# A variance job of eight small products cut into four parts at four steps in a row

### What is the reference?

```python
x_flat = x.reshape(B, Cc, N).transpose(0, 2, 1)          # 16 x 1024 x 128
mu = jnp.mean(x, axis=-1, keepdims=True)
var = jnp.var(x, axis=-1, keepdims=True)
x_norm = (x - mu) * jax.lax.rsqrt(var + eps) * g + b
qkv = x_norm @ qkv_w.T                                     # 8 heads of 16
attn = softmax(q @ k^T * scale);  out = attn @ v;  out = out @ proj_w.T + proj_b + x_flat
```

### What does the change do?

The variance job at step 8 becomes four jobs at steps 6, 7, 8 and 9. Each computes two chunks into a ring bank of its own and is moved to two columns of `var8` by VectorE. Parts 0 and 1 wait for the first half of the squares alone. GpSimd's power waits for the move of part 3. All other jobs keep their steps.

```diff
-    [(2, "center0", "next"), (4, "center1", "next"), (8, "var", "next"), (12, "rstd0", "next"), (14, "rstd1", "next"),
+    [(2, "center0", "next"), (4, "center1", "next"), (6, "var0", "next"), (7, "var1", "next"),
+     (8, "var2", "next"), (9, "var3", "next"), (12, "rstd0", "next"), (14, "rstd1", "next"),
...
-                    moved(pool, i, "var")
+                    moved(pool, i, "var3")
...
-                k = int(name[-1]) if name[-1] in "01" else 0
+                k = int(name[-1]) if name[-1].isdigit() else 0
...
-                if name == "var":
-                    ins = nc.vector.tensor_scalar(var8[:, :], bank[:, 0:NCH], LN_EPS, None, ALU.add)
+                if name.startswith("var"):
+                    ins = nc.vector.tensor_scalar(var8[:, 2 * k:2 * k + 2], bank[:, 0:2], LN_EPS, None, ALU.add)
...
-                    pe.wait_ge(s_sq, 2 * (i + 2))
-                    for c in range(NCH):
-                        ins = nc.tensor.matmul(bank[:, c:c + 1], chunk(sq, c), inv_c[:, :], start=True, stop=True)
+                    pe.wait_ge(s_sq, 2 * (i + 1) + k // 2 + 1)
+                    for c in range(2):
+                        ins = nc.tensor.matmul(bank[:, c:c + 1], chunk(sq, 2 * k + c), inv_c[:, :], start=True, stop=True)
```

### Where does the old version spend its time?

One profiled execution on the slowest core, in us unless ns is written; L12 is line 12 of the kernel. 1 busy time (PEld: TensorE's weight loads), 2 busy tenths in 40 slices (PEclk: granted clock), 3 DMA queues, 4 the chain that ended last, 5 costly groups with the idle time before them and its releaser, 6 DMA issues.

```text
span 2734.8 us, 48817 instructions
## 1 busy us (share of the span) xinstructions
PE 2517.2 (92%) x14346; PEld 1173.2 (43%) x14346; DVE 1858.3 (68%) x2146; ACT 1648.2 (60%) x3136; POOL 538.2 (20%) x629
## 2 busy tenths in 40 slices
PE   5999999999999999999999999489999999999994
PEld 2333333333333333333333333355555565555552
DVE  6788788788788788788778784145555555555562
ACT  1677777777777777777767777145544455444540
POOL 3211211211211211211211200022221222122220
PEclk7899999999999999999999999689999999999996
DMA  2132232232232232232232230004333342333323
GB/s 50 35 66 57 46 72 56 45 72 56 44 69 56 48 71 55 47 71 55 46 69 52 52 65 23 26 16 103 82 79 105 100 100 77 92 92 108 92 72 105
DMA packets 170802, 179.62 MB, mean 66 GB/s; under 512 B 36617, under 2 KB 137993, under 8 KB 170761
## 3 DMA queue, kind: packets, MB, share of 16 engines
q1 hardware_dynamic: 170760, 179.09, 28.8%
HBM read 67.81 MB, written 50.89 MB: 43 GB/s over the span
## 4 chain that ended last, share of the span: by engine, by line
PE 84%; ACT 6%; DVE 3%; issue 3%; DMA 2%; SPq 0%; POOL 0%; ACTq 0%; DVEq 0%; POOLq 0%
PE banks L1170 23%; PE banks L1182 19%; PE banks L1329 8%; PE banks L1316 6%; ACT probs L788 5%; PE banks L1340 4%; PE banks L1097 2%; PE banks L1283 2%; PE banks L1299 2%; PE banks L1270 2%; PE banks L1094 1%; PE banks L1086 1%; PE banks L1107 1%; PE banks L1121 1%; PE banks L1100 1%
## 5 line engine op out<-in xcount | busy, mean ns | idle before, releaser
L946 DVE TENSOR_REDUCE neg_max<-banks 128x1 f32<-128x1024 f32 x1024 | 1236.1, 1222 | 298.9 <-PE banks L1159 294.7
L788 ACT ACTIVATE probs<-banks 128x512 f32<-128x512 f32 x2048 | 1092.9, 599 | 405.3 <-PE banks L1170 402.2
L1170 PE MATMUL banks<-qs,ks 50*128 50x512 f32 x2048 | 790.9, 458 | 61.4 <-ACT probs L788 60.1
L1159 PE MATMUL banks<-ks,qs 48*128 48x512 f32 x2048 | 797.4, 466 | 14.1 <-DMA ks<-parts 10.4
L1170 PEld LDWEIGHTS banks<-qs,ks 50*128 50x128 f32 x2048 | 330.4, 188 | 744.3 <-ACT probs L788 428.2
L1182 PE MATMUL banks<-probs,v_ones 128*32 128x512 f32 x4096 | 562.3, 622 | 0.0
L1159 PEld LDWEIGHTS banks<-ks,qs 48*128 48x128 f32 x2048 | 334.3, 191 | 31.7 <-DVE neg_max L946 17.2
L1329 PE MATMUL banks<-probs,v_new 128*128 128x512 f32 x512 | 261.2, 609 | 0.0
L1316 PE MATMUL banks<-ks,qs 128*128 128x512 f32 x768 | 249.2, 436 | 2.9 <-DVE ks L1010 1.7
L1040 DVE TENSOR_REDUCE neg_max<-banks 128x1 f32<-128x1024 f32 x128 | 156.6, 1224 | 105.4 <-PE banks L1316 105.3
L627 POOL TENSOR_SCALAR v_ones<-v_new 128x256 f32<-128x256 f32 x64 | 26.4, 413 | 774.0 <-PE banks L1182 674.5
(11 more groups left out here) (175 smaller groups left out, 2521.7 us busy)
## 6 DMA issues: line engine op xcount, KB each, us to landing
qs<-parts SPq DMA_DIRECT2D x384, 64.0 KB, 2.3
ks<-parts SPq DMA_DIRECT2D x384, 64.0 KB, 2.3
up_dram<-centered SPq DMA_DIRECT2D x64, 256.0 KB, 3.2
z_h<-up_dram SPq DMA_DIRECT2D x64, 256.0 KB, 4.4
down_dram<-parts SPq DMA_DIRECT2D x128, 128.0 KB, 2.1
v_ones<-down_dram SPq DMA_DIRECT2D x32, 512.0 KB, 4.8
x_in<-in_x SPq DMA_DIRECT2D x16, 512.0 KB, 3.3
heads_out<-pv SPq DMA_DIRECT2D x256, 32.0 KB
```

Of the source, the lines that this page charges most:

```text
L788: nc.scalar.activation(probs[:, g % RING, q, :], banks[:, ring_bank(i, j), :], ACT.Exp, scale=SCALE0).then_inc(s_exp, 1)
L946: nc.vector.tensor_reduce(neg_max[:, p % 2, j, c:c + 1], banks[:, 2 * j:2 * j + 2, :].rearrange("n a m -> n (a m)"), AX_X, ALU.max, negate ...
L1159: ins = nc.tensor.matmul(banks[:, 2 * (t % 2) + k, :], qs[r:r + KROWS, p, c * P:(c + 1) * P], ks[r:r + KROWS, p, k * HALF:(k + 1) * HALF], ...
L1170: nc.tensor.matmul(bank, ks[r:r + KROWS + 2, p, c * P:(c + 1) * P], qs[r:r + KROWS + 2, p, k * HALF:(k + 1) * HALF], start=True, stop=True ...
```

### How long did it take before?

| what | before |
|---|---|
| time, median of 3 runs | 2734.71 us (2727.95 to 2741.75) |
| the profiled execution's own time, and its span | 2736.48 us, 2734.8 us |
| granted TensorE clock, mean over the span | 0.957 |
| busy: TensorE, VectorE, ScalarE, GpSimd | 92%, 68%, 60%, 20% |
| maximum of one step, L946, VectorE | 1.22 us |
| values of one odd step, L1182, eight passes at clock 1.00 | 1.07 us |
| one diagonal tile, L647, GpSimd (eight in a row) | 0.372 us |
| move of the variance, L895, VectorE | 0.167 us |

### What was expected?

TensorE was taken to bound the first phase. The 2.3 us saved per image was eaten by idling at rstd0; a slow clock there, 16 x 1.2 = 19 us slower, gave 2753 us, range 2726 to 2772.

### Did it help?

The edit cost 0.55% of the run time.

| | before | after |
|---|---|---|
| time, median of 18 runs each | 2737.45 us | 2751.89 us |
| ratio after to before | | 1.0055, 95% interval 1.0042 to 1.0067 |
| profiled execution, its span | 2736.48 us, 2734.8 us | 2757.09 us, 2755.4 us |
| granted TensorE clock over the span | 0.957 | 0.959 |

The kernel is 14.4 us slower, although the granted clock is no lower. Lines of the changed kernel stand one higher than before (L1094 is L1095).

The account below looks back on a forecast made before the run.

Parts of the forecast that it names:

- the chain that ends later: VectorE's move of the last part, GpSimd's power, diagonal tiles: diagonals to end at 609.5 instead of 607.43.
- the stop at rstd: At rstd0 TensorE was to idle 2.3 us per image, waiting for the diagonals.
- the gain of cutting the burst: Steps 6 to 9 at full clock: TensorE reaches rstd0 at about 607.2 instead of 609.47, 2.3 us saved per image.
- its 19 us: Total slowdown over the first phase: 16 images at 1.2 us each, 19 us slower.
- a slow clock behind the stop: Slow clock moves to rstd0 and step 13, behind TensorE's idle time there, costing some 1.2 us per image.
- the 2.3 us of its sum: TensorE's predicted idle time at rstd0 per image, waiting for the diagonals: 2.3 us.
- expected rstd to start when it had: rstd0 would start about when it did before, TensorE arriving sooner but idling 2.3 us.
- a part there is nearly free: Step 6 has 1.18 us for matmuls of about 0.67, so its 0.49 us part costs almost nothing.
- the late start of the power: Last part moved only behind step 9's maximum (1.22) and reciprocal (0.54): power starts at 604.85, against 602.78.
- full clock through step 9: With the burst cut into 0.49 us in each of steps 6 to 9, TensorE's clock stays full through step 9.

### Why the time was met, and which steps were not

An image here is one iteration of the first phase, at full clock when TensorE's granted clock is 1.00 throughout; a half-clock image has a stretch at 0.50. rstd0 is the first half of the rstd matmul. The times of single images come from one profiled execution of each kernel.

**The main cause.** The change moved the last piece of the variance from step 8 to step 9. What hangs on it is a serial chain on other engines: VectorE's move, GpSimd's power (1.64 us) and eight diagonal tiles (2.80 us), and the rstd matmul, which stayed at step 12. TensorE, which has almost no slack there, now arrives first and stands still for about 1.45 us on 12 of the 15 images behind the first (22.4 us in 13 waits, of which 5.1 are the first image's alone and were there before). Handing rstd its first four diagonal tiles without waiting for the other four removed that wait, with the four parts left where they were: an image at full clock fell from 103.12 to 101.73 us, and the kernel from 2751.9 to 2733.9 us. Moving the four parts one step earlier left 0.35 us of wait and gave 2730.1 us; one step later made it 2.76 us and 2781.6 us. The same halves in the kernel before left an image at full clock at 101.08 us.

**The sum as it came out.** At full clock an image costs 101.08 us before and 103.12 after, 2.04 more: 1.39 of it is the wait, as its removal shows, and 0.65 stays with the cut. Steps 6 to 9 took 605.02 - 597.68 = 7.34 us in four parts and 1017.59 - 1010.78 = 6.81 with one burst in a full-clock image: a part holds TensorE for 0.54 us, four of them 2.16 against 1.88. Another 0.26 lies in step 9, whose own matmuls took 604.49 - 602.57 = 1.92 us against 1017.59 - 1015.93 = 1.66; what held them is not shown. Against this stands the clock: in the profiled executions the stretches at half clock cost 103.14 - 101.08 = 2.06 us an image before and 104.29 - 103.12 = 1.17 after, so 0.89 comes back. 2.04 - 0.89 = 1.15 us an image, 17 us over 15 images, beside 14.4 us between the medians.

**What the prediction had right.** It named the chain that ends later, the stop at rstd, that the gain of cutting the burst is eaten there, and the time: 2753 us, against 2751.9 measured. That the number came so close is luck: its 19 us were the price of a slow clock behind the stop, which mostly did not come, and about as much, 17 us, came from the sum above.

**What it had wrong, by steps.**

- It had the slow clock move behind the wait, at 1.2 us an image for 16 images; this was the term that made its 19 us. That step failed. Of the 13 images compared in the changed kernel, ten have the wait of 1.46 us, and behind it the clock stays at 1.00 in nine. In the tenth it fell, and the image took 104.66 us instead of 103.12. At 2.76 us, with the parts one step later, it fell each time and cost 1.55 us. So the price of a fall was near what it took, but nearly all images were spared it; whether the 2.3 us of its sum would bring the fall is not shown. In its place the slowdown comes from rstd starting later: 12.71 us behind the beginning of step 6, against 12.19 in a half-clock image of before and 10.64 in a full-clock one. The prediction took the half-clock image, which was the usual one, as the base for both, and so expected rstd to start when it had.
- It sized the wait at 2.3 us; it is 1.46. The diagonals ended about as it summed, 12.56 us behind the beginning of step 6 instead of some 12.2. But TensorE needed 11.25 us to reach rstd where the prediction's sum gives 9.9: steps 7 and 9 took 2.43 and 2.45 us instead of 2.15, and steps 10 and 11 together 3.18 where the sum leaves about 2.65.
- It took step 6 to have 1.18 us for matmuls of about 0.67, so that a part there is nearly free. But the first matmuls of step 7 run in that stretch too, and TensorE is idle for only 0.22 us of it. Steps 6 and 7 took 1013.39 - 1010.78 = 2.61 us before, at full clock, and 601.31 - 597.68 = 3.63 after: 1.02 us for two parts of 0.54, so they were paid almost in full.
- It put the late start of the power down to VectorE's maximum and reciprocal. The reciprocal ran from 604.94 to 605.48, and TensorE had ended the last part only at 605.10, so the position behind the values of step 9 held it nearly as long; the reciprocal's own share is a few tenths at most.
- It expected full clock through step 9. That holds for most images, but three of 13 have a stretch at half clock that begins between the third part and the fourth and makes the image 2.6 to 7.0 us longer.

### What carries over to other kernels?

When a job is cut into parts at later steps, price the chain that waits for the last part, not the part: here 4.7 us of power and diagonal tiles had half a microsecond of room in a full-clock image, and one step of lateness used it up. The same cut one step earlier left a wait of 0.35 us and was faster than the kernel before: 2730.1 us, ratio 0.9968 (0.9949 to 0.9987). Slack that a half-clock image shows is not there once the clock is better, so here the base for such a sum was the best image of the trace, not the usual one. A wait on a bulk result can often be shortened without moving anything, by signalling the half that the first consumer reads.

### What did the runs show of the hardware?

In 11 of 13 images of the kernel before, the granted clock of TensorE fell from 1.00 (2.4 GHz) to 0.50 (1.2 GHz) within 1 us of the end of a stretch that the profile counts as fully busy: 1.87 us of one-column matmuls. Eight passes of values then took up to 1.94 us against 1.06. With the same sixteen passes in four pieces of 0.6 us nine of 13 images keep full clock, but where it fell amid the pieces it stayed low for longer, some 10 to 20 us against 3 to 10: one such image took 107.2 us instead of 103.1. The Trainium skill, in "TensorE: Matmul & The Clock Gate", under "What's actually happening", has the default clock as the throttled one, which activity releases. This case's rows agree for a true stop: behind 2.76 us without a matmul the clock was 0.50 in every one of 13 images, behind 1.46 us in one of ten.

On GpSimd a power of 128 x 8 elements took 1.64 us, as long as four multiplications of 128 x 128 at 0.372 us and more: it is the longest single instruction of the chain from the squares to the diagonal tiles.
